# Nineteen unused matmuls in three pauses of an attention's last step

**Trace summary.** The page is one execution under the profiler, slowest core; times in us unless marked ns, Lnnn a source line. Parts: engine busy times, 40 slices in busy tenths (PEclk is TensorE's granted clock), DMA queues, the critical chain, the costliest instruction groups (busy, mean ns, idle before and its releaser), DMA issues.

```text
span 607.8 us, 12453 instructions
## 1 busy us (share of the span) xinstructions
PE 540.1 (89%) x4258; PEld 502.9 (83%) x4258; DVE 439.7 (72%) x1028; ACT 263.1 (43%) x429; POOL 220.4 (36%) x209
## 2 busy tenths in 40 slices
PE   2999787999999999999999787767999999999982
PEld 2999687999989989999899673446899999999982
DVE  7889856577687776776877757654777777877753
ACT  1222443244342542443425106505585595585560
POOL 0266410202112012021020105017688788777464
PEclk9999697899999999999999867869999999999997
DMA  8798535111201202112012008404466466357160
GB/s 206 175 223 245 143 70 137 24 36 17 51 17 34 51 0 51 34 17 51 18 33 51 2 21 220 136 7 116 122 154 165 102 135 151 95 126 154 19 170 31
DMA packets 62009, 54.97 MB, mean 90 GB/s; under 512 B 29204, under 2 KB 52564, under 8 KB 61182
## 3 DMA queue, kind: packets, MB, share of 16 engines
q1 hardware_dynamic: 52830, 46.04, 29.8%
q0 software_dynamic: 9152, 8.59, 8.3%
HBM read 39.32 MB, written 18.27 MB: 95 GB/s over the span
## 4 chain that ended last, share of the span: by engine, by line
PE 48%; ACT 14%; DVE 13%; issue 9%; SPq 5%; DMA 4%; POOL 3%; DVEq 2%; POOLq 1%; ACTq 0%
PE PS L1059 7%; PE PS L758 7%; PE PS L735 6%; PE PS L714 5%; ACT wide L1106 4%; PE PS L1057 4%; ACT hTh L1250 3%; PE PS L742 2%; PE PS L749 2%; PE PS L751 2%; PE PS L750 2%; DVE hTl L1757 2%; PE PS L722 2%; PE PS L729 2%; DVEq L1309 2%
## 5 line engine op out<-in xcount | busy, mean ns | idle before, releaser
L1832 POOL TENSOR_TENSOR rs<-ve,nhalf 111x1 f32<-111x1 f32 (+2 forms) x40 | 26.1, 653 | 272.0 <-DVE ve L1400 189.6
L1966 POOL DMA_INDIRECT running_sums<-ye,gid x42 | 74.5, 1774 | 31.3 <-DVE ye L1781 22.1
L1059 PE MATMUL PS<-w2hl,hTh 128*128 128x384 f32 (+1 forms) x288 | 82.6, 357 | 0.0
L1057 PE MATMUL PS<-w2hl,hTl 128*128 128x192 f32 (+1 forms) x288 | 73.4, 255 | 3.7 <-DVE hTl L1757 3.7
L1940 POOL DMA_INDIRECT xe<-routed_rows,gid x48 | 52.9, 1101 | 42.1 <-DVE gid L1722 27.2
L1057 PEld LDWEIGHTS PS<-w2hl,hTl 128*128 128x128 f32 (+1 forms) x288 | 53.7, 187 | 5.8 <-issue 5.2
L1034 PE MATMUL PS<-xeT,w1h 128*128 128x370 f32 x252 | 56.0, 330 | 0.0
L1059 PEld LDWEIGHTS PS<-w2hl,hTh 128*128 128x128 f32 (+1 forms) x288 | 53.0, 184 | 0.5
L1757 DVE TENSOR_TENSOR hTl<-hf,hTh 128x740 fp32r<-128x740 f32 x42 | 39.0, 928 | 19.4 <-ACT hTh L1250 18.4
L714 PE MATMUL PS<-xT,wh 128*128 128x222 f32 x264 | 47.3, 290 | 4.9 <-DVE xT L1414 4.9
L1034 PEld LDWEIGHTS PS<-xeT,w1h 128*128 128x128 f32 x252 | 44.2, 188 | 0.0
(11 more groups left out here) (258 smaller groups left out, 1321.5 us busy)
## 6 DMA issues: line engine op xcount, KB each, us to landing
wide<-x SPq DMA_DIRECT2D x24, 288.0 KB, 9.2
w1r<-L_ffn_W SPq DMA_DIRECT2D x16, 384.0 KB, 4.9
rel_scores<-wide SPq DMA_DIRECT2D x66, 73.0 KB
w2r<-L_ffn_W SPq DMA_DIRECT2D x8, 576.0 KB, 4.4
w1r<-L_ffn_W SPq DMA_DIRECT2D x16, 192.0 KB, 4.6
wide<-rel_scores SPq DMA_DIRECT2D x22, 111.0 KB, 2.3
out<-running_sums SPq DMA_DIRECT2D x1, 1776.0 KB, 7.5
h_tokens<-narrow SPq DMA_DIRECT2D x24, 72.0 KB, 2.5
```

The source lines that it names most:

```text
L1057: pe.matmul(PS[0:n, bank, 0:D], hTl[:, c, at], w2hl[:, c, 0, :], start=(c == 0), stop=False, skip_group_check=True)
L1059: last = pe.matmul(PS[0:n, bank, 0:2 * D], hTh[:, c, at], both(w2hl[:, c, :, :]), start=False, stop=(c == HC - 1), skip_group_check=True)
L1966: p_.indirect_dma_start(sums, at, ye[0:r, e % 2, n, :], None, bounds_check=B * T + NT * 128 - 1, oob_is_err=True, compute_op=ALU.add).then ...
```

**Timings so far.**

| what | value |
|---|---|
| time, median of 3 runs | 610.34 us (608.87 to 610.34) |
| the profiled execution's own span | 607.8 us |
| TensorE busy, share of the span | 89% |
| VectorE, ScalarE, GpSimd busy | 72%, 43%, 36% |
| chain that ended last: TensorE, ScalarE, VectorE | 48%, 14%, 13% |
| granted TensorE clock, mean of the span | 0.940 |
| granted clock from 336 to 342 us | 1.00 |
| granted clock from 344 to 360 us | 0.50 |
| granted clock from 360 to 362 us | 0.80 |

**Computes.**

```python
content = jnp.einsum('bhtk,bhsk->bhts', q + r_w_bias[None, :, None, :], k)
rel = relative_shift(jnp.einsum('bhtk,rhk->bhtr', q + r_r_bias[None, :, None, :], r_k))
attn = jax.nn.softmax(content + rel, axis=-1)
out = jnp.einsum('bhts,bhsv->bhtv', attn, v)
h = h + (out.transpose(0, 2, 1, 3).reshape(b, t, H * V) @ Wo + bo)
# then: layer norm, gate logits, top 2 of 8 experts by priority and capacity, expert products
```

**Patch.** In `last_step` of TensorE's program, ten unused matmuls go into bank 2 behind the gate product, ahead of the transposes of the probabilities; the wait for the copies of bank 2's former content moves ahead of them. Five go into bank 0 behind the transposes of the second group's probabilities. Four go into bank 0 behind the transposes of the second group's outputs, ahead of the projection.

```diff
--- before.py
+++ after.py
@@ -873,14 +873,16 @@
                 s = STEPS - 1
                 pe.wait_ge(s_h1[0], s)
                 gate(s - 1)
+                pe.wait_ge(s_xT, STEPS + 1)
+                keep_warm(10, 2)
                 pe.wait_ge(s_p[0], s + 1)
                 probs_transposed(0)
                 pe.wait_ge(s_p[1], s + 1)
-                pe.wait_ge(s_xT, STEPS + 1)
                 pe.wait_ge(s_l, s)
                 for j in range(H):
                     last = pe.transpose(heads(2, T)[0:T, j, :], pb[0:T, 1, j * G:j * G + T], ident[0:T, 0:T])
                 last.then_inc(s_ptp[1], 1)
+                keep_warm(5, 0)
                 pe.wait_ge(s_pt[0], s + 1)
                 pe.wait_ge(s_v[0], s + 1)
                 probs_values(0)
@@ -900,6 +902,7 @@
                     last = pe.transpose(PS[:, 4 + c // 3, (c % 3) * G:(c % 3) * G + T],
                                         o_sb[0:T, 1, c * 128:(c + 1) * 128], ident[0:T, 0:T])
                 last.then_inc(s_otp[1], 1)
+                keep_warm(4, 0)
                 pe.wait_ge(s_ot[0], s + 1)
                 pe.wait_ge(s_h1[0], s)
                 output_product(0)
```

**Estimate beforehand.** Bounds in turn: TensorE at half clock, and VectorE with routing work between its copies. Projection 2.1 us sooner, its products 1.75 and 0.2 us shorter: 4.0 us, less a little, giving 606.6 us, 8 in 10 between 604.8 and 609.2.

**Outcome.** Run time stayed within half a per cent, down by 0.43%.

| what | before | with the change |
|---|---|---|
| median | 610.34 us (608.87 to 611.73, 9 runs) | 608.10 us (605.90 to 608.73, 9 runs) |
| ratio, with its 95% interval | 1 | 0.9957 (0.9944 to 0.9970): 1.8 to 3.4 us less |
| span of the profiled execution | 607.8 us | 605.3 us |
| mean granted clock | 0.940 | 0.952 |

A forecast was written before the change was run, and what follows sets the result against it.

The forecast's parts named there:

- The first filler, ten matmuls behind the gate product, holds the clock, and ends just ahead of the transposes.: Last attention step, pause from 341.7 to 344.1 us: ten matmuls fill it and end near 343.9, just ahead of the transposes.
- The transposes of the probabilities gain nothing, since VectorE's routing work sets the first copy.: Last attention step, if the clock holds: no gain at these transposes, as VectorE's routing work sets the probabilities' first copy.
- VectorE's second division of the value products starts 1.5 us sooner.: Last attention step: of 3 us saved in the value products half counts; second division begins at about 352.3 us.
- The clock holds through the output transposes and the projection, but for a little in the pause ahead of the output transposes.: End of attention: output transposes about 0.6 us shorter, projection's first 18 products 1.75 us less, second 18 0.2 less.
- The four fillers ahead of the projection fit their pause.: Pause ahead of the projection, 0.9 us: the filler fits, and the projection begins near 354.7 us, 2.1 us sooner.
- The sum, 4.0 us.: Last attention step through projection: projection 2.1 us sooner, its products 1.75 and 0.2 us shorter, less a little for clock sag.
- Behind the projection the chain shifts as a whole.: After the projection: the routing chain shifts as a whole; no separate gain or loss was given.

**Why the time came out inside the range, by another road than the forecast's.**

The change made the kernel 2.2 us faster by the medians (610.34 to 608.10 us; 1.8 to 3.4 us by the ratio's interval), where 3.7 us were forecast with a range from 604.8 to 609.2 us. **The largest part of the measured gain is not the one that was forecast: 0.8 us come from a load of TensorE's instructions that the added instructions move out of the gather of the first expert's rows, and 0.6 us from the faster value products in the attention's last step.** These are means over three traces of the kernel before and two of the changed one, whose spans differ by 2.2 us; 0.3 us more lie in the routing between the two, 0.2 us ahead of the first added matmul, and 0.2 us behind the gather. Below, the stage is the stretch from ScalarE's copy of the first gate rows in that last step to the last residual add, and times "into the stage" count from that copy.

- *The first filler, ten matmuls behind the gate product, holds the clock, and ends just ahead of the transposes.* It did: ten matmuls in 2.32 us, with the granted clock at 1.00 where it had fallen.
- *The transposes of the probabilities gain nothing, since VectorE's routing work sets the first copy.* So it was: the copy of the probabilities starts 6.5 us into the stage in both kernels, although the transposes ahead of it take 1.03 us in place of 1.84.
- *VectorE's second division of the value products starts 1.5 us sooner.* It did, by about 1.7 us (12.0 us into the stage against 13.7), as VectorE went from one division straight to the next. This is what the first two fillers earned.
- *The clock holds through the output transposes and the projection, but for a little in the pause ahead of the output transposes.* This step failed. The granted clock fell earlier, at about 349.5 us, in the second value products, behind the last 1.0 us of the pause ahead of the value products, which the five fillers leave empty. From there all was as slow as before: the output transposes 1.37 us in place of the hoped-for 0.8, the projection's first 18 products 3.2 us from the second on, unchanged, where 1.75 us were to be saved. The clock was back only some 4.5 us after the projection's start; in the kernel before it was 4.0 us, so there too half clock reached well into the projection. The Trainium skill ("TensorE: Matmul & The Clock Gate", section "What's actually happening") says that the throttled state is the default and activity releases it; the trace agrees so far as the clock came back during the projection's unbroken run of products.
- *The four fillers ahead of the projection fit their pause.* They would have at full clock, where they take 1.04 us. At half clock they took 1.89 us and outlasted VectorE's copy of the low halves of the transposed outputs, for which the projection waits, so the projection started 0.85 us sooner than before and not 2.1. The four alone, put into the kernel before, made the stage 0.4 to 0.6 us longer (22.95 us against 22.38 to 22.52).
- *The sum, 4.0 us.* It was about right for a clock that holds: with nine fillers in place of five and six more behind the second value products, so that the two open pauses are filled, the clock stayed at 1.00 in the one trace of that kernel, the stage took 18.65 us, 3.7 to 3.9 us less than before, and the kernel 604.17 us (ratio 0.9923, 0.9895 to 0.9951). The change itself got 0.6 us of it.
- *Behind the projection the chain shifts as a whole.* This failed too, and in the change's favour. In all three traces of the kernel before, a load of TensorE's instructions (one packet, 0.02 MB) falls into the gather, 5.7 to 5.9 us behind the write of the slot table that starts it. One of the 16 parts of the third gathered tile then lands 0.7 to 1.2 us behind the other 15, and the tile's transposes, which wait for it, start 8.0 to 8.5 us behind the write. The 38 instructions of the 19 added matmuls move that packet to 3.2 us ahead of the slot table, all 16 parts land by 7.3 us, and the transposes start at 7.4 us. Four unused matmuls of 8 columns, put alone into the kernel before ahead of the projection, with eight instructions and 0.27 us of work, do the same while the clock in the stage stays as before: packet at 1.4 us, transposes at 7.2 us, gather 7.72 us against 8.50 to 8.97. The whole time with these four was 609.18 us beside 610.33 (ratio 0.9985, 0.9968 to 1.0003), which alone would not be clear of noise. The Trainium skill ("Runtime: NRT & Kernel Launch", section "Instruction fetch mechanics") has instructions come in 16 KiB blocks of 256 and calls the cost of a block boundary mostly hidden; the packet's size agrees, but here one boundary cost 0.8 us in one place and did not show in the gather in two others.

So the range held a time that two errors made between them: 3.4 us too much in the stage, 1.2 us too little in the routing and the gather. That the time fell inside the range is luck: with the stage's 0.6 us alone it would have been about 609.7 us, outside it. What is left open: why the clock, with the same ten and five fillers, fell 9.9 and 10.0 us into the stage in the two traces of the change, and only 13.8 us into it, behind the next empty pause (1.3 us, ahead of the output transposes), in a trace with the last four fillers taken out.

**What to carry to other kernels.**

Fill a chain of pauses to the end of the work that is to be fast: here the stage gained 0.6 us with pauses left partly empty and 3.7 to 3.9 us with all of them filled. A filler placed where the clock has already fallen takes longer and can delay what it was to speed up: four matmuls took 1.89 us here in place of 1.04. Judge a small change stage by stage from a common point in the traces, and over several traces of both kernels; here the stage had 0.6 us of 2.2. When instructions are added or taken away, look at where the instruction queue's packets fall afterwards: a load that moved out of a waiting stretch outweighed the edit's intended gain here, 0.8 us against 0.6.

**What the runs showed of the hardware that was not expected.**

Eight instructions more on TensorE moved an instruction load of the gather stretch by more than 4 us (from 5.7 to 5.9 us behind the write of the slot table to 1.4 us), and shortened the gather from 8.5 to 9.0 us to 7.7 us. While the load fell into the gather, one of the 16 parts of a tile's landing came 0.7 to 1.2 us behind the other 15, and TensorE waited for that one. The moment at which the granted clock falls differed by 4 us between executions whose instructions up to the end of the output transposes are the same (9.9, 10.0 and 13.8 us behind ScalarE's copy of the first gate rows). The start of the stage, all ahead of the change, lay between 339.0 and 341.5 us in nine traces; that spread alone is as large as the gain that was to be measured.
